# Constant products on TensorE, 128-row operands and a column-wise batch-norm in the opening of an audio-tower kernel

## The chip, the cores and the metric

The program runs on one core of a Trainium2 chip. The metric is the device time of one execution, in microseconds; the kernel before takes 446.3 us (median of three runs, 444.66 to 446.93). Lower is better.

## The reference

Everything is float32. `x` has 16 samples of 4 channels and 375 time steps. Three parts follow one another:

```
for i in range(9):                        # token part: dilated convolutions
    d = 2 ** i
    h = conv1d(x, conv_w[i], pad=2*d, dilation=d) + conv_b[i]
    h = relu(h) * scale[i] + shift[i]     # batch norm, scale = gamma*rsqrt(var+eps)
    x = x + h[:, :, :375]
h = transpose(conv1d(x, out_w) + out_b)   # (16, 375, 64)
h = h + attention(layernorm(h))           # 8 heads of 32, a gate, softmax over 375
h = h + ffn(layernorm(h))                 # 8 experts, signs of weights and inputs
```

The attention applies a second layer norm with its own scale and shift, three projections, a sigmoid gate and a final projection. The last part gates 8 experts per token, sums their weights, takes the sign of the sum and of the input, and multiplies the product by a scale. The kernel looks the signs of all 256 sums of experts up in a table that it builds itself.

## The kernel before, in words

Each engine runs its own list of instructions, written out by hand, and they meet through semaphores. There is an opening, and then a loop over the samples, unrolled, one step a sample.

**Opening.** The 16 samples and 4 channels lie together on 64 partitions (`BC`), the 375 time steps along the free axis. One convolution (`n` from 0 to 8) is six float32 products on TensorE (L451): three taps for each of two column cuts (0 to 188 and 188 to 375), whose results go to partitions 0 to 63 and 64 to 127. The trace has two records for each float32 product. VectorE does the first cut's bias and relu (L780), ScalarE the second's (L649). VectorE then forms the new `x` (L785) from `hr`, the scale `bn_s` and `xt`, which is the old `x` plus the shift, made by GpSimd (L990) while TensorE works. GpSimd also makes `bn_s` and `bn_t` for all nine convolutions at the start (L977 to L985). The new `x` lets the next convolution begin (semaphore `x_ready`).

In between, TensorE makes the table of expert sums: two products of 8 rows and 512 columns (`table_mm`, L425) behind each convolution but the first and the fifth. ScalarE turns them into signs (L635). Behind the fifth come the bias products (L458, L459). VectorE prepares weights behind its L785 (L791 to L830).

**From convolutions to tokens.** Nine products with `x` as the stationary operand (L480, 65 rows: the 64 and a row of ones) make the tokens of 16 samples, in three parts of 3, 6 and 7 samples. VectorE copies the first part, ScalarE the two others (L673). The variances follow (VectorE's L836 to L839), then GpSimd's powers (`deviations`, L996) and squares (`square_late`, L1008). VectorE normalises samples 0 to 2.

**First steps.** Steps are numbered from -2. Step -2 transposes sample 0 (L504, `tokT`), step -1 makes its projections (`q1 q0 k0 k1`, then gates and values), each by three products, ScalarE's copy (L690) and VectorE's remainder (L878). SyncE then moves `qk` into `stack` by eight transfers (L405), and step 0's scores (L601) wait for all of them through `stacked`. In front of that wait TensorE does 14 constant products (`WARM`, L613). In step 0 and later all engines work on three or four samples at once.

Two lines set what TensorE does beside this. `keep_busy(count)` issues products of a constant tile, 128 rows by 512 columns of f16, into an unused bank (L431). Before, its counts `OPEN` and `FILL` are all zero.

## Time and profile before

| | |
|---|---|
| median of three runs | 446.3 us |
| the profiled execution | 445.09 us |
| its span | 443.3 us |
| TensorE busy | 387.2 us, 87% |
| VectorE busy | 355.7 us, 80% |
| ScalarE busy | 333.6 us, 75% |
| GpSimd busy | 268.6 us, 61% |
| first scores product of step 0 begins | 75.00 us |
| HBM read, written | 26.95 MB, 2.58 MB |

The span is the time from the first to the last instruction of the profiled execution; the 1.8 us around it are start and end of the program. Busy shares are means over stages that have different limits, so the opening is read by itself, from the stretches and the order of time. In the rows below, PE is TensorE, PEld its weight load, DVE VectorE, ACT ScalarE, POOL GpSimd and SP SyncE. Where two engines end an item in the same stretch, the one that the next item waited for counts.

### The profile page before, as it was taken

To read this page: it belongs to the slowest core of one execution; us is meant where nothing else is said; L and a number is where in the kernel's file an instruction comes from. 1 tells how busy PE (TensorE), PEld (TensorE's weight loads), DVE (VectorE), ACT (ScalarE), POOL (GpSimd) and SP (SyncE) were. 2 spreads that over 40 slices of the span, in tenths; PEclk is the share of its full clock that TensorE was granted. 3 is DMA by queue.
4 is the path that set the end of the run, shared out by engine and by line. 5 is a ranking of instruction groups with operands and counts; after the bars stand their busy time and mean duration, and the time that the engine had idled before them with its cause. 6 is when DMAs were issued, how large, how long until landed. Compare 5 with 4: busy or idle time off the path is not lost.

```text
span 443.3 us, 9312 instructions
## 1 busy us (share of the span) xinstructions
PE 387.2 (87%) x3064; PEld 222.7 (50%) x3064; DVE 355.7 (80%) x853; ACT 333.6 (75%) x1046; POOL 268.6 (61%) x438
## 2 busy tenths in 40 slices
PE   1999984689899989999999999999999999987662
PEld 1434432234465645565555564656556565544562
DVE  3344743978899989999999999999999999987530
ACT  1344351799999988999999999999999989887000
POOL 3342458225657867677768676767777645556552
PEclk9999997899999999999999999999999999999556
DMA  7000047677694869595978787878868695941340
GB/s 156 5 1 1 0 59 82 87 147 102 130 190 146 122 169 147 151 147 172 120 190 121 186 141 169 148 157 168 147 176 128 164 146 164 133 151 55 101 150 9
DMA packets 29866, 54.71 MB, mean 123 GB/s; under 512 B 4361, under 2 KB 23129, under 8 KB 29818
## 3 DMA queue, kind: packets, MB, share of 16 engines
q1 hardware_dynamic: 22378, 28.38, 43.4%
q0 software_dynamic: 6912, 25.17, 17.7%
q10 hardware_dynamic: 528, 0.58, 0.6%
q8 instruction: 24, 0.39, 0.5%
q14 instruction: 24, 0.20, 0.2%
HBM read 26.95 MB, written 2.58 MB: 67 GB/s over the span
## 4 chain that ended last, share of the span: by engine, by line
POOL 43%; issue 23%; PE 17%; ACT 6%; DVE 5%; DMA 4%; SPq 1%; POOLq 1%; DVEq 0%
POOL entry L1048 8%; POOL vn L1023 6%; ACT probs L749 4%; PE scores L425 4%; PE scores L451 4%; POOL z L1036 3%; POOL st L1030 3%; POOL zsp L364 2%; DMA stack<-qk 2%; POOL yo L1068 2%; POOL yo L1066 2%; POOL zsg L1038 2%; PE scores L480 2%; POOL x L1032 2%; POOL cen L366 2%
## 5 line engine op out<-in xcount | busy, mean ns | idle before, releaser
L749 ACT ACTIVATE probs<-scores,mx 125x375 f32<-125x375 f32 x384 | 220.0, 588 | 32.0 <-DVE mx L936 29.9
L936 DVE TENSOR_REDUCE mx<-scores 125x1 f32<-125x375 f32 x384 | 189.0, 535 | 19.9 <-PE scores L601 18.5
L601 PE MATMUL scores<-stack 128*125 128x375 f16 x384 | 118.6, 349 | 15.8 <-ACT probs L749 8.1
L1023 POOL TENSOR_TENSOR vn<-vv,ri 125x128 f32<-125x128 f32 x96 | 38.2, 398 | 98.0 <-DVE ri L922 97.9
L601 PEld LDWEIGHTS scores<-stack 128*125 128x125 f16 x384 | 47.9, 137 | 76.0 <-ACT probs L749 51.1
L749 ACT ACTIVATION_READ_ACCUMULATOR probs<-scores,mx 125x1 f32 x384 | 84.2, 219 | 0.0
L904 DVE TENSOR_TENSOR entry<-entry,sgn 125x1024 f16<-125x1024 f16 x96 | 77.0, 819 | 5.8 <-DMA entry<-sign_table,idx 5.8
L583 PE MATMUL attend<-probs,vn 125*32 125x375 f32 x768 | 78.0, 494 | 2.0 <-POOL vn L1023 1.9
L564 PE MATMUL work<-ident,entry 125*128 125x125 f16 x768 | 62.2, 229 | 7.2 <-DVE entry L904 7.1
L564 PEld LDWEIGHTS work<-ident,entry 125*128 125x128 f16 x768 | 53.1, 105 | 14.4 <-DVE entry L904 10.5
L1048 POOL DMA_INDIRECT entry<-sign_table,idx x48 | 47.5, 990 | 18.0 <-issue 14.6
L878 DVE SCALAR_TENSOR_TENSOR qk<-work,qk 128x375 f16<-128x375 f32 x64 | 34.2, 535 | 5.9 <-ACT qk L690 5.9
L513 PE MATMUL work<-znT,wh 128*128 128x375 f16 x96 | 32.5, 339 | 7.3 <-DVE m L890 4.3
L690 ACT ACTIVATE qk<-work 128x375 f16<-128x375 f32 x64 | 32.6, 510 | 5.4 <-PE work L516 5.3
L514 PE MATMUL work<-znT,wl 128*128 128x375 f16 x96 | 32.1, 335 | 0.0
L583 PEld LDWEIGHTS attend<-probs,vn 125*32 125x32 f32 x768 | 16.8, 109 | 25.7 <-issue 18.7
L451 PE MATMUL scores<-xa,cw 64*64 64x188 f32 (+9 forms) x100 | 18.2, 504 | 9.1 <-DMA cp<-in_conv_p 6.0
L534 PE MATMUL work<-wfh,att 128*125 128x65 f32 x192 | 24.4, 279 | 0.0
L990 POOL TENSOR_SCALAR xt<-xa,bn_t 64x375 f32<-64x375 f32 x9 | 12.9, 1436 | 18.7 <-DVE xa L785 18.6
L513 PEld LDWEIGHTS work<-znT,wh 128*128 128x128 f16 x96 | 11.3, 118 | 24.5 <-ACT vv L705 9.2
L534 PEld LDWEIGHTS work<-wfh,att 128*125 128x125 f32 x192 | 23.5, 198 | 0.1
L996 POOL TENSOR_TENSOR stat<-stat,half 125x30 f32<-125x30 f32 (+3 forms) x5 | 17.1, 3429 | 9.9 <-DVE stat L839 9.9
(137 smaller groups left out, 627.3 us busy)
## 6 DMA issues: line engine op xcount, KB each, us to landing
stack<-qk SPq DMA_DIRECT2D x128, 187.5 KB, 6.3
out<-yo SPq DMA_DIRECT2D x16, 93.8 KB
sign_table<-table SPq DMA_DIRECT2D x1, 1024.0 KB, 8.4
entry<-sign_table,idx POOLq DMA_INDIRECT x48, 5.7
w<-in_w_in ACTq DMA_DIRECT2D x2, 256.0 KB, 5.2
cw<-in_conv_w SPq DMA_DIRECT2D x1, 384.0 KB, 6.6
ow<-in_out_w SPq DMA_DIRECT2D x1, 260.0 KB
bits<-in_c_bits SPq DMA_DIRECT2D x1, 128.0 KB
```

The source lines that it names most:

```text
L451: mm = pe.matmul(scores[BC * c:BC * c + BC, n % 2, 0, lo - cuts[c][0]:hi - cuts[c][0]], cw[:, n * TAPS + k, :], cur[0:BC, lo - sh:hi - sh] ...
L513: pe.matmul(o[:, 0:N], wh[:, col:col + 128], znT[:, src, :], start=True, stop=False)
L534: mm = pe.matmul(o[0:TP, (C + 1) * t:(C + 1) * (t + 1)], att[:, g, TP * t:TP * t + TP], wfh[:, g, :], start=False, stop=(g == HG - 1), ski ...
L564: mm = pe.matmul(pack[:, TP * t:TP * t + TP], entry[0:TP, t, 128 * k:128 * k + 128], ident[0:TP, 0:TP], start=(k == 0), stop=(k == 15), sk ...
L583: mm = pe.matmul(attend[32 * h:32 * h + 32, 0:N], vn[:, g % SLOTS, h, :], probs[:, g % SLOTS, h, :], start=(g % TT == 0), stop=(g % TT == ...
L601: pe.matmul(scores[0:TP, i // 2, i % 2, 0:N], slots[:, 0, i, hg, TP * t:TP * t + TP], slots[:, 1, i, hg, :], start=True, stop=True).then_i ...
L749: act.activation(probs[:, g % SLOTS, i, :], scores[0:TP, h % 2, i % 2, 0:N], ACT.Exp, scale=-1.0, bias=mx[:, g % SLOTS, i:i + 1], accum_ou ...
L878: dve.scalar_tensor_tensor(qk[:, 2 * (i // 2) + 1, i % 2, :], work[:, ring.bank(name), 0:N], (-SCALE if i < 2 else 1.0), qk[:, 2 * (i // 2 ...
L904: dve.tensor_tensor(e, e, signs.unsqueeze(2).to_broadcast([TP, C // 2 // LOW, PAIRS, LOW]), ALU.mult).then_inc(prod_ready, 1)
L936: dve.tensor_reduce(mx[:, k // 4 % SLOTS, k % 4:k % 4 + 1], scores[0:TP, k // 2 % 2, k % 2, 0:N], AX.X, ALU.min).then_inc(max_ready, 1)
L1023: pool.tensor_tensor(vn[:, g % SLOTS], vv[which][:, t, 128 * hg:128 * hg + 128].rearrange("p (h d) -> p h d", d=D), ri[:, g % SLOTS, :].un ...
L1048: pool.indirect_dma_start(entry[:, t, :], None, stored_table, bass.IndirectOffsetOnAxis(ap=idx[:, t:t + 1], axis=0)).then_inc(gathered[t], 16)
```

## The change

Six things change. (1) `OPEN` becomes 5 and `FILL` (8, 1, 1, 1, 2, 1, 1, 1, 2): constant products ahead of the first convolution and behind each one; three more behind the transposes of step -2, and four behind the product `k1` of step -1, while the count in front of the wait for the stacks goes from 14 to 4. (2) The operands of the convolutions are 128 rows high: `xa` is, and its rows 64 to 127 are set to one, `cw` is, and its rows 64 to 127 are set to zero. (3) The batch-norm constants are made by VectorE around one power on GpSimd, column 0 first and the eight others later, and VectorE makes the first `xt`. (4) ScalarE's loads of `w_in`, `ln_g` and `ln_b` go to SyncE's queue, and VectorE's preparation of weights moves back by one convolution in part. (5) Of each four stack transfers of sample 0, two are issued by SyncE and two by ScalarE. (6) The last square goes from ScalarE to GpSimd, between two powers.

The core of the diff, without context (a line of "..." stands for what is left out):

```diff
-OPEN = 0
-FILL = (0,) * BLOCKS
+OPEN = 5
+FILL = (8, 1, 1, 1, 2, 1, 1, 1, 2)

...
-WARM = 14
+WARM = 4

...
-        cw = sb("cw", [BC, BLOCKS * TAPS, BC])
+        cw = sb("cw", [128, BLOCKS * TAPS, BC])

...
-        xa = [sb(f"xa{i}", [BC + 1, N]) for i in range(2)]
+        xa = [sb(f"xa{i}", [128, N]) for i in range(2)]

...
-        bn_ready = sem("bn_ready")
+        bn_ready, bn_power, cw_set, ld_cp = sem("bn_ready"), sem("bn_power"), sem("cw_set"), sem("ld_cp")

...
+        def stack_rows(eng, dst, r, i):
+            part = 2 * i + (r % 2 if i else r // 2)
+            eng.dma_start(dst[D * r:D * r + D, i].rearrange("p h g n -> p h (g n)"),
+                          qk[:, part].rearrange("p g n -> p (g n)")).then_inc(stacked, 16)

...
-            sp.dma_start(cp[:], conv_p).then_inc(ld_conv, 16)
-            sp.dma_start(cw[:, TAPS:], conv_w[:, TAPS:]).then_inc(ld_conv_rest, 16)
+            sp.dma_start(cp[:], conv_p).then_inc(ld_cp, 16)
+            sp.dma_start(cw[0:BC, TAPS:], conv_w[:, TAPS:]).then_inc(ld_conv_rest, 16)
+            for r in range(2):
+                sp.dma_start(w32[C * r:C * r + C, :], w_in).then_inc(ld_win, 16)
+            for dst, src in ((lng, ln_g), (lnb, ln_b)):
+                sp.dma_start(dst[:], src).then_inc(ld_b, 16)
+            sp.dma_start(wf[:], w_fin).then_inc(ld_w, 16)
+            sp.dma_start(gb[:], gate_b).then_inc(ld_w, 16)
-            sp.dma_start(wf[:], w_fin).then_inc(ld_w, 16)
-            sp.dma_start(gb[:], gate_b).then_inc(ld_w, 16)

...
-                        for r in range(4):
-                            part = 2 * i + (r % 2 if i else r // 2)
-                            sp.dma_start(stack[1 - par][D * r:D * r + D, i].rearrange("p h g n -> p h (g n)"),
-                                         qk[:, part].rearrange("p g n -> p (g n)")).then_inc(stacked, 16)
+                        for r in range(2 if b == 0 else 4):
+                            stack_rows(sp, stack[1 - par], r, i)

...
-            pe.wait_ge(ld_conv, 32)
+            pe.wait_ge(ld_conv, 16)
+            pe.wait_ge(ones_set, 2)
+            pe.wait_ge(cw_set, 1)
+                    pe.wait_ge(cw_set, 2)

...
-                                       cw[:, n * TAPS + k, :], cur[0:BC, lo - sh:hi - sh],
+                                       cw[:, n * TAPS + k, :], cur[:, lo - sh:hi - sh],

...
-            pe.wait_ge(ones_set, 4)

...
-                    pe.matmul(part_bank(i, t), xa[BLOCKS % 2][:, t:N:TT], owc[:, lo:hi, :].rearrange("k b c -> k (b c)"),
+                    pe.matmul(part_bank(i, t), xa[BLOCKS % 2][0:BC + 1, t:N:TT], owc[:, lo:hi, :].rearrange("k b c -> k (b c)"),

...
+                    if at(s, -2):
+                        keep_busy(3)

...
+                        if at(s, -1) and name == QK[-1]:
+                            keep_busy(WARM)

...
-            act.dma_start(cw[:, 0:TAPS], conv_w[:, 0:TAPS]).then_inc(ld_conv, 16)
+            act.dma_start(cw[0:BC, 0:TAPS], conv_w[:, 0:TAPS]).then_inc(ld_conv, 16)
-            for r in range(2):
-                act.dma_start(w32[C * r:C * r + C, :], w_in).then_inc(ld_win, 16)
-            for dst, src in ((lng, ln_g), (lnb, ln_b)):
-                act.dma_start(dst[:], src).then_inc(ld_b, 16)
-            act.wait_ge(ld_conv, 32)
+            act.wait_ge(ld_cp, 16)

...
-            def square_last():
-                lo, hi = LATE[2]
-                act.activation(sq[:, lo:hi].rearrange("p b t c -> p (b t) c"),
-                               cen[:, lo:hi, :, 0:C].rearrange("p b t c -> p (b t) c"), ACT.Square).then_inc(ln_a, 1)

...
-                            square_last()
+                            for i, last in ((QK_FIRST, QK[1]), (1 - QK_FIRST, QK[3])):
+                                act.wait_ge(work_dve, ring.freed(last))
+                                for r in (2, 3):
+                                    stack_rows(act, stack[nxt], r, i)

...
-                dve.memset(xa[i][BC:BC + 1, :], 1.0).then_inc(ones_set, 1)
+                dve.memset(xa[i][BC:128, :], 1.0).then_inc(ones_set, 1)
-            dve.wait_ge(ld_conv, 32)
+            dve.wait_ge(ld_cp, 16)
+            dve.tensor_scalar(bn_s[:], cp[0:BC, 4, :], EPS, None, ALU.add).then_inc(bn_ready, 1)
+            def shifts(lo, hi, power, k):
+                dve.wait_ge(bn_power, power)
+                dve.tensor_tensor(bn_s[:, lo:hi], bn_t[:, lo:hi], cp[0:BC, 1, lo:hi], ALU.mult).then_inc(bn_ready, 1)
+                dve.wait_ge(bn_ready, k + 1)
+                dve.tensor_tensor(bn_t[:, lo:hi], bn_s[:, lo:hi], cp[0:BC, 3, lo:hi], ALU.mult).then_inc(bn_ready, 1)
+                dve.wait_ge(bn_ready, k + 2)
+                dve.tensor_tensor(bn_t[:, lo:hi], cp[0:BC, 2, lo:hi], bn_t[:, lo:hi], ALU.subtract).then_inc(bn_ready, 1)
+                dve.wait_ge(bn_ready, k + 3)
+            shifts(0, 1, 1, 1)
+            dve.wait_ge(ld_x, 16)
+            dve.tensor_scalar(xt[:], xa[0][0:BC, :], bn_t[:, 0:1], None, ALU.add).then_inc(shifted, 1)

...
-                if n == 1:
+                if n == 0:
+                    shifts(1, BLOCKS, 2, 4)
+                if n == 2:
-                if n == 2:
+                if n == 3:
-                if n == 3:
+                if n == 4:
-                if n == 4:
+                if n == 5:
+                    dve.wait_ge(w_high, 2)
+                    dve.scalar_tensor_tensor(wl[:, 0:q3i], w32[:, 0:q3i], lng[:, 0:1], wh[:, 0:q3i], ALU.mult,
+                                             ALU.subtract).then_inc(w_ready, 1)
+                if n == 5:
-                if n == 5:
-                    dve.wait_ge(w_high, 2)
-                    dve.scalar_tensor_tensor(wl[:, 0:q3i], w32[:, 0:q3i], lng[:, 0:1], wh[:, 0:q3i], ALU.mult,
-                                             ALU.subtract).then_inc(w_ready, 1)

...
-                    dve.wait_ge(ln_a, 2)
+                    dve.wait_ge(sq_done, 3)

...
-            pool.wait_ge(ld_conv, 32)
-            pool.tensor_scalar(bn_s[:], cp[0:BC, 4, :], EPS, None, ALU.add).then_inc(bn_ready, 1)
-            pool.wait_ge(bn_ready, 1)
-            pool.tensor_tensor(bn_t[:], bn_s[:], half[0:BC, 0:BLOCKS], ALU.pow).then_inc(bn_ready, 1)
-            pool.wait_ge(bn_ready, 2)
-            pool.tensor_tensor(bn_s[:], bn_t[:], cp[0:BC, 1, :], ALU.mult).then_inc(bn_ready, 1)
-            pool.wait_ge(bn_ready, 3)
-            pool.tensor_tensor(bn_t[:], bn_s[:], cp[0:BC, 3, :], ALU.mult).then_inc(bn_ready, 1)
-            pool.wait_ge(bn_ready, 4)
-            pool.tensor_tensor(bn_t[:], cp[0:BC, 2, :], bn_t[:], ALU.subtract).then_inc(bn_ready, 1)
-            pool.wait_ge(bn_ready, 5)
-            pool.wait_ge(ld_x, 16)
-            for n in range(BLOCKS):
+            pool.memset(cw[BC:128, 0:TAPS], 0.0).then_inc(cw_set, 1)
+            pool.wait_ge(cw_set, 1)
+            pool.memset(cw[BC:128, TAPS:], 0.0).then_inc(cw_set, 1)
+            pool.wait_ge(cw_set, 2)
+            for lo, hi in ((0, 1), (1, BLOCKS)):
+                pool.wait_ge(bn_ready, 1)
+                pool.tensor_tensor(bn_t[:, lo:hi], bn_s[:, lo:hi], half[0:BC, lo:hi], ALU.pow).then_inc(bn_power, 1)
+            pool.wait_ge(bn_ready, 7)
+            for n in range(1, BLOCKS):

...
-            for i in range(3):
-                deviations(*LATE[i], 3 + i)
+            deviations(*LATE[0], 3)
+            square_late(2)
+            deviations(*LATE[1], 4)
+            deviations(*LATE[2], 5)

```

Where the order changes, the rows of each engine's own list are shown, before and now. `work<-warm` is a constant product. TensorE, the start of its list before:

```order
L451 MATMUL scores<-xa,cw 64x188 [waits ld_x,ld_conv,warm_set]
L451 MATMUL scores<-xa,cw 64x187 x3
L451 MATMUL scores<-xa,cw 64x186
L451 MATMUL scores<-xa,cw 64x187
L451 MATMUL scores<-xa,cw 64x188 [waits ld_conv_rest,x_ready]
```

TensorE now, the same place, up to the second convolution's table products:

```order
L438 MATMUL work<-warm 128x512 [waits warm_set]
L438 MATMUL work<-warm 128x512 x4
L461 MATMUL scores<-xa,cw 64x188 [waits ones_set,cw_set,ld_x,ld_conv]
L461 MATMUL scores<-xa,cw 64x187 x3
L461 MATMUL scores<-xa,cw 64x186
L461 MATMUL scores<-xa,cw 64x187
L438 MATMUL work<-warm 128x512 x8
L461 MATMUL scores<-xa,cw 64x188 [waits cw_set,ld_conv_rest,x_ready]
```

The first convolution stands between five and eight constant products, and its wait no longer takes in the load of `cp`, which has a semaphore of its own (`ld_cp`).

GpSimd, from its second constant to the powers of the variances, before:

```order
L973 MEMSET num 128x1
L977 ISA
L977 TENSOR_SCALAR bn_s<-cp 64x9 [waits ld_conv,consts_set]
L979 TENSOR_TENSOR bn_t<-bn_s,half 64x9 [waits bn_ready]
L981 TENSOR_TENSOR bn_s<-bn_t,cp 64x9 [waits bn_ready]
L983 TENSOR_TENSOR bn_t<-bn_s,cp 64x9 [waits bn_ready]
L985 TENSOR_TENSOR bn_t<-cp,bn_t 64x9 [waits bn_ready]
L990 TENSOR_SCALAR xt<-xa,bn_t 64x375 [waits ld_x,bn_ready]
L990 TENSOR_SCALAR xt<-xa,bn_t 64x375 [waits x_ready] x8
```

GpSimd now, the same place:

```order
L996 MEMSET num 128x1
L998 MEMSET cw 64x192 [waits consts_set]
L1000 MEMSET cw 64x1536 [waits cw_set]
L1004 ISA
L1004 TENSOR_TENSOR bn_t<-bn_s,half 64x1 [waits bn_ready,cw_set]
L1004 TENSOR_TENSOR bn_t<-bn_s,half 64x8 [waits bn_ready]
L1008 TENSOR_SCALAR xt<-xa,bn_t 64x375 [waits x_ready,bn_ready]
L1008 TENSOR_SCALAR xt<-xa,bn_t 64x375 [waits x_ready] x7
```

Only the powers and eight of the nine `xt` stay on GpSimd, and two fills of `cw` come in front of them. The other small operations are now on VectorE.

SyncE, the stack transfers of sample 0 (the first four rows) and the first of sample 1, now; before there was `x3` in the second and fourth row:

```order
L327 DMA stack<-qk 32x4x750 [waits work_dve]
L327 DMA stack<-qk 32x4x750
L327 DMA stack<-qk 32x4x750 [waits work_dve]
L327 DMA stack<-qk 32x4x750
L327 DMA stack<-qk 32x4x750 [waits work_dve,stacked]
```

ScalarE now, at the copies of `q1 q0 k0 k1` of step -1; before, the square L678 stood where its four transfers are:

```order
L693 ACTIVATE qk<-work 128x375 [waits work_full] x4
L327 DMA stack<-qk 32x4x750 [waits work_dve]
L327 DMA stack<-qk 32x4x750
L327 DMA stack<-qk 32x4x750 [waits work_dve]
L327 DMA stack<-qk 32x4x750
L701 ACTIVATE gate<-work,gbh 128x375 [waits work_full]
```

ScalarE's share of the transfers can only be issued behind its copy of `k1`.

## Rows read from the trace of the kernel before

**Rows 1.** The page: TensorE's granted clock in 40 equal slices of the span.

```profile
PEclk9999997899999999999999999999999999999556
```

**Rows 2.** Stretches: length, busy us (items) PE PEld DVE ACT POOL, clock, DMA share, GB/s.

```profile
11.20:43.30 32.10, 32.09 (x120) 13.54 (x120) 14.56 (x32) 11.85 (x23) 11.67 (x8) 1.00 0.01 2
43.30:56.20 12.90, 12.90 (x24) 6.27 (x23) 8.63 (x27) 5.18 (x10) 5.04 (x3) 1.00 0.00 1
...
61.20:75.00 13.80, 7.11 (x37) 3.08 (x36) 5.67 (x15) 4.67 (x9) 11.03 (x3) 0.92 0.89 111
```

**Rows 3.** Order of time, products of 375 columns, in three places.

```profile
58.56 0.52 PE L516 MATMUL work<-one,add 128*128 128x375 f16 x1
58.87 0.52 PE L513 MATMUL work<-znT,wh 128*128 128x375 f16 x1
...
62.53 0.38 PE L513 MATMUL work<-znT,wh 128*128 128x375 f16 x1 [0.22 <-DVE qk L878]
...
150.50 0.33 PE L513 MATMUL work<-znT,wh 128*128 128x375 f16 x1
150.66 0.32 PE L514 MATMUL work<-znT,wl 128*128 128x375 f16 x1
```

**Rows 4.** Order of time, one convolution: start, us, engine, line, what.

```profile
15.28 2.14 PE L451 MATMUL scores<-xa,cw 64*64 64x188 f32 x12
...
17.35 1.22 PE L425 MATMUL scores<-ex,bits 8*128 8x512 f32 x1
...
17.46 0.40 DVE L780 TENSOR_SCALAR hr<-scores,cp 64x188 f32<-64x188 f32 x1 [1.84 <-PE scores L451]
...
17.96 0.60 DVE L785 SCALAR_TENSOR_TENSOR xa<-hr,bn_s,xt 64x375 f32<-64x375 f32 x1
...
19.35 2.14 PE L451 MATMUL scores<-xa,cw 64*64 64x188 f32 x12
```

**Rows 5.** Order of time: the stack transfers and what runs beside them.

```profile
61.16 27.35 SPq L405 DMA_DIRECT2D stack<-qk  x16
...
64.83 10.24 POOL L996 TENSOR_TENSOR stat<-stat,half 125x30 f32<-125x30 f32 x2 [2.77 <-DVE stat L839]
```

**Rows 6.** The chain of waits: the transfer that step 0 waits for.

```profile
65.78 9.18 DMA stack<-qk
```

**Rows 7.** The chain of waits at the start: start, us, what.

```profile
1.39 4.49 DMA cp<-in_conv_p
...
6.38 1.85 POOL bn_t L979
...
9.16 1.26 POOL xt L990
...
11.21 2.13 PE scores L451 x12
```

**Rows 8.** Transfers by line: KB, median us from issue to landing.

```profile
cw<-in_conv_w SPq DMA_DIRECT2D x1, 384.0 KB, 6.6
...
xa<-in_x SPq DMA_DIRECT2D x1, 93.8 KB, 2.7
```

**Rows 9.** Order of time, VectorE and GpSimd together, in the fifth convolution.

```profile
22.56 1.21 DVE L801 TENSOR_TENSOR owc<-ow,owc 65x1024 f32<-65x1024 f32 x1
22.73 2.14 POOL L990 TENSOR_SCALAR xt<-xa,bn_t 64x375 f32<-64x375 f32 x1 [2.85 <-DVE xa L785]
```

**Rows 10.** Order of time, from the token products to sample 0's transposes.

```profile
47.63 5.78 PE L480 MATMUL scores<-owc,xa 65*125 65x390 f32 x8
...
55.15 0.16 DVE L839 TENSOR_SCALAR stat<-stat 125x9 f32<-125x9 f32 x1
...
57.11 0.80 ACT L730 ACTIVATE znT<-work 128x750 f16<-128x750 f16 x1
```

**Rows 11.** The page's groups: busy us, mean ns, idle before and releaser.

```profile
L878 DVE SCALAR_TENSOR_TENSOR qk<-work,qk 128x375 f16<-128x375 f32 x64 | 34.2, 535 | 5.9 <-ACT qk L690 5.9
```

**Rows 12.** A stretch within step 0 before the clock fell, columns as in rows 2.

```profile
83.00:86.60 3.60, 1.59 (x8) 0.79 (x8) 3.60 (x8) 2.49 (x8) 0.98 (x3) 1.00 1.12 130
```

## The prediction

> **What bounds the kernel now.** I read the granted clock of the page first, then the stretches of the opening, then the order of time inside them, and last the chain of waits. The page puts the clock at 0.9 or more in nearly all slices [rows 1], and the stretches print 1.00 up to 56 us [rows 2]. The products contradict this. Around 58.6 us, products of 375 columns start 0.31 us apart, which is 1.2 GHz; at 150 us the same product starts 0.16 us behind the one before it, which is 2.4 GHz [rows 3]. The change comes at about 62.5 us (0.38 us for a product that took 0.52). So the column holds no reading before that, and TensorE spends the opening at the lower level. It does so although it is busy for 32.09 of 32.10 us and then for 12.90 of 12.90 [rows 2]. What it does in that time are products of 64, 8 and 65 rows; the clock went up once products of 128 rows came.
>
> In one convolution TensorE is the bound [rows 4]. Six products take from 15.28 to 17.35 us (2.07), the table's pair to 19.35 (2.00). The next x is there at 17.96 + 0.60 = 18.56 us, 0.79 us before TensorE takes it up. Behind the opening comes a transfer: the stacks are issued from 61.16 us and step 0's scores begin at 75.00, at the end of the 9.18 us wait for the last one [rows 5, 6]. The sixteen DMA engines are busy for 0.89 of that stretch [rows 2]. From 75 us on the instructions and their order stay as they are, 368 us that I leave alone.
>
> **The change, term by term.** The sum is made against the profiled execution, 445.1 us. I take it that the clock is raised early and held, and price the rest at 2.4 GHz. A constant product of 512 columns costs 0.427 us at the lower level and 0.214 us at the upper, by the spacing in [rows 3] times 512/375.
>
> *Start of the second convolution: 11.21 us before [rows 7].* TensorE no longer waits for cp, which landed at 5.88 us (1.39 + 4.49). x is issued at about 0.7 us and takes 2.7 [rows 8], so it is there at 3.4 us. Five constant products at the lower level take 2.1 us, from 1.4 to 3.5, and hide in that. The first convolution runs from 3.6 to 5.7 us, then come eight constant products: 3.4 us at the lower level, 1.7 at the upper. TensorE is then busy with 128-row products without a gap from 1.4 us on, and the clock should rise within this stretch; I put the end of the eight at 7.9 us, between 7.0 and 9.1. Beside it stands the batch-norm. The load of w_in is out of the first microseconds, so cp should land near 4 us; 5.88 is the other end. One column of the power costs little beside 1.85 us for nine [rows 7]; taking 0.5, with four small VectorE operations, xt at 0.4, L780 and L785, x is there 3.1 us after cp, at 7.1 us (9.0 at the other end). GpSimd's fill of cw, 1536 elements, has no row: by the cheapest row, VectorE's fills at about 1 ns an element, 1.5 us; by xt's 1.26 us for 375 elements, 5.0 us, which would hold the power up to 6.7 us and add 2 us. I take the first, since nothing is read in a fill. cw's other 384 KB took 6.6 us and landed at 8.85 [rows 8], with w_in beside it; without w_in it comes earlier. Second convolution at 8.1 us: **-3.1 us**, between -2.0 and -4.2.
>
> *Eight convolutions, 32.2 us before (11.21 to 43.37).* At the upper level the six products take 1.03 us and the pair 1.00, and with one constant product TensorE is busy for 2.25 us. This is no longer the end of it. The ring through VectorE is: products 1.03 plus 0.17 to the reader, L780 and its gap 0.5, L785 0.6, and 0.1 back to TensorE, 2.4 us. Padding rows costs nothing: a product streams columns. GpSimd's xt, 1.26 us behind x, is needed 1.64 us behind it, so it stays hidden except beside a long VectorE operation: beside L801 it took 2.14 us [rows 9]. That turns into a wait of about 0.6 us once and 0.4 us once more (beside the 768-column remainder). The fifth convolution has the bias products, 1.3 us, and two constants: 2.85 us. VectorE's moved preparations fit but for 0.2 us. Sum: 2.4, 2.45, 2.4, 2.85, 3.0, 2.8, 2.3 and, for the short last one, 2.1 us: 20.3 us, **-11.9 us**. If nothing but TensorE's halved share counted it would be 18; with every L990 at 2.14 us, 24.
>
> *Tokens to q: 17.8 us before (43.37 to 61.16).* TensorE's 12.9 us halve. ScalarE's 5.18 us of copies and signs [rows 2] come next, and put znT at about 8.8 us behind the start instead of 14.5 [rows 10]. But VectorE was free only at 55.3 us, 11.9 behind the start, and of its way only the first three products, 1.2 us, get shorter. So it is free 10.8 us behind the start, and two remainders of 0.54 us [rows 11] end at 11.9. The three constant products behind the transposes lie in ScalarE's copy of znT. I take 12.0: **-5.8 us**, between -7.2 (VectorE hidden too) and -2.5 (clock lost, below).
>
> *Stacks: 13.8 us.* Eight transfers of 187.5 KB, 1.5 MB. Two queues shorten the issuing, but ScalarE's first transfer waits for the copy of k1, by when SyncE's two have only begun to move. The Trainium skill has a rule against this part ("DMA: Bandwidth & Descriptors", Issuing engines are not separate DMA queues): transfers started by different engines run on the same sixteen DMA engines, and only issue time is saved. By that rule the term is nil; the busy share of 0.89 with one queue agrees. Rows alone bound it: nil, or, if the second queue made the engines fill their 11 us of data with a third less, -3.5 us. I take 0. ScalarE pays 2.6 us of issuing in place of a square of 1.0 us, with 10 us until it is needed. GpSimd's last two powers, 10.24 us, ended with the stacks at 75.07 us [rows 5]; the square put in front of them (1.8 us) and their earlier arguments leave them level with the stacks again, and GpSimd's first product for step 0 is wanted some 4 us later. **0 us**.
>
> *Step 0 and after.* The clock fell to 0.50 in the wait for the stacks before, and will again: 0 us, between -1.5 and +1.5.
>
> Sum: -3.1 - 11.9 - 5.8 = -20.8 us, 445.1 to 424.3 us. The runs of before have their median 1.2 us above the profiled execution, which I add in part: **425 us**.
>
> **The rivals.**
> *The clock falls again in the token products.* They have 65 rows, the kind beside which it stayed down, with a gap while signs are waited for; in [rows 12] it fell behind a stretch with 1.59 of 3.60 us busy. Against it: whether such products hold a clock already up no row shows. The seven-sample tiles, the transposes, the constants and the q products at 1.2 GHz cost 2.3 + 0.3 + 0.6 + 0.9 us, less 0.8 that VectorE hides: +3.3, 428 us.
> *It falls midway through the convolutions.* Their table products have 8 rows, and one constant product is little. Four slow convolutions (+6), and the tokens as before with their constants (+6): 437 us.
> *The second queue does speed the stacks up:* 421.5 us.
> *Slower: the clock does not rise.* Then the operands' height changes nothing and the constants are work on the path. Convolution two starts at 3.6 + 2.1 + 3.4 = 9.1 us (-2.1), ten constants stand in TensorE's own list (+4.3), the three at step -2 add 0.4: +2.6, 448 us. It decides from where no product starts 0.16 us behind a 375-column one before step -1. For it speaks that 45 us of full business did not raise the clock; against it that 128-row products did, within 5 us of 57.96.
> A rule of the Trainium skill ("TensorE: Matmul & The Clock Gate", Why this matters for your kernels) says that TensorE kept busy gets its full clock. By that rule the opening would run at 2.4 GHz already and the change would end like this last rival; the spacing of 0.31 us disagrees, so the rule moves none of its 3 in 100.
>
> **How the numbers follow.** Raised and held 0.52, lost in the tokens 0.22, lost in the convolutions 0.10, faster stacks 0.12, slower 0.03, and 0.01 for a gain that all but vanishes. The likeliest case gives 425 us, by its own bounds 421 to 430. To hold the time 8 times in 10 the range takes in the second and the fourth case and a late fill or load: 419 to 432 us. A difference under 0.5% cannot be told from none. Faster 0.96, within 0.5% 0.01, slower 0.03.
>
> **What would show it.** Conv products that start a next stage about 1.05 us on, from the second convolution; a period of 2.3 to 3.0 us; in the list of waits L785 behind xt now and then; the second convolution near 8 us, the tokens near 28, the first scores near 54. It would be wrong if six products still took 2.07 us, if xt or the first power ended the waits of each convolution, or if the stretch from q to the scores differed from 13.8 us by over 1.

## The result

The changed kernel takes 426.9 us (median of 4 runs, 426.05 to 428.21) against 446.6 us (4 runs) before, a ratio of 0.957 with a 95% interval of 0.953 to 0.961. The forecast was 425 us, within 419 to 432. A ratio leaves out executions over 1.5% slower than the fastest of the same kernel; medians and lists take in all of them. The profiled execution has a span of 424.2 us against 443.3, so 19.1 us are to be found in it.

The page of the changed kernel, its span, TensorE's row and its clock; slices are 10.6 us:

```profile
span 424.2 us, 9359 instructions
...
PE 374.7 (88%) x3084; PEld 217.3 (51%) x3084; DVE 357.5 (84%) x861; ACT 332.8 (78%) x1045; POOL 269.3 (63%) x437
...
PEclk9995859999999999999999999999999999999756
```

The same in stretches, cut where the opening's stages meet (columns as in [rows 2]; the clock column says nothing ahead of the first change that the trace holds, here the fall at 30.0 us): up to the second convolution, the convolutions, tokens to q, the stacks, the rest.

```profile
0.00:7.70 7.70, 6.26 (x25) 2.53 (x25) 4.92 (x17) 1.90 (x3) 4.28 (x11) 1.00 0.68 145
7.70:28.10 20.40, 20.30 (x131) 9.48 (x131) 14.71 (x32) 12.43 (x25) 11.63 (x8) 1.00 0.21 34
28.10:44.30 16.20, 15.82 (x42) 7.29 (x41) 9.74 (x29) 6.94 (x15) 9.25 (x5) 0.58 0.00 1
44.30:58.10 13.80, 5.98 (x30) 2.65 (x30) 5.67 (x15) 3.76 (x8) 13.04 (x5) 0.72 0.89 111
58.10:424.20 366.10, 326.39 (x2859) 195.34 (x2859) 322.50 (x768) 307.80 (x997) 231.04 (x411) 0.96 0.70 140
```

Set against before, stage by stage:

| from, to | before | changed | difference | forecast |
|---|---|---|---|---|
| start, second convolution | 11.2 | 7.7 | -3.5 | -3.1 |
| second convolution, tokens | 32.2 | 20.4 | -11.8 | -11.9 |
| tokens, first stack transfer | 17.8 | 16.2 | -1.6 | -5.8 |
| first stack transfer, first scores | 13.8 | 13.8 | 0.0 | 0 |
| first scores, end of the span | 368.3 | 366.1 | -2.2 | 0 |

Three things stand out. The gain lies in the opening's convolutions, in the size forecast. The tokens gave little: their clock reads 0.58. And 2.2 us come from a stretch with the same instructions in the same order.

The end of the first convolution, in order of time (start, us, engine, line, what): the eight constants and the second convolution.

```profile
5.76 2.05 PE L438 MATMUL work<-warm 128*128 128x512 f16 x8
...
7.74 1.17 PE L461 MATMUL scores<-xa,cw 128*64 128x188 f32 x12
```

From the first of the eight to the convolution it is 1.98 us. All of them at 1.2 GHz would take 3.4 us, at 2.4 GHz 1.7, so the clock rose early among them, about 6.1 us. The third convolution, in order of time, answers to [rows 4]:

```profile
10.22 1.17 PE L461 MATMUL scores<-xa,cw 128*64 128x188 f32 x12
...
11.32 0.69 PE L432 MATMUL scores<-ex,bits 8*128 8x512 f32 x1
...
11.43 0.41 DVE L801 TENSOR_SCALAR hr<-scores,cp 64x188 f32<-64x188 f32 x1 [1.36 <-PE scores L461]
...
11.94 0.60 DVE L806 SCALAR_TENSOR_TENSOR xa<-hr,bn_s,xt 64x375 f32<-64x375 f32 x1
...
12.38 0.39 PE L438 MATMUL work<-warm 128*128 128x512 f16 x1
...
12.70 1.17 PE L461 MATMUL scores<-xa,cw 128*64 128x188 f32 x12
```

From the six products to the table's pair it is 1.10 us (2.07 before), from the pair to the constant product 1.06, and from that 0.32 to the next convolution: 2.48 us. The products now have 128 rows, and take about half as long.

The tokens, and then the products of q and k, answer to [rows 10] and [rows 3]:

```profile
29.23 0.69 PE L432 MATMUL scores<-ex,bits 8*128 8x512 f32 x1
...
29.77 0.81 PE L432 MATMUL scores<-ex,bits 8*128 8x512 f32 x1
...
30.52 5.78 PE L489 MATMUL scores<-owc,xa 65*125 65x390 f32 x8
...
42.30 0.52 PE L525 MATMUL work<-znT,wl 128*128 128x375 f16 x1
42.61 0.52 PE L527 MATMUL work<-one,add 128*128 128x375 f16 x1
...
44.29 0.33 PE L524 MATMUL work<-znT,wh 128*128 128x375 f16 x1 [0.16 <-DVE qk L901]
44.46 0.32 PE L525 MATMUL work<-znT,wl 128*128 128x375 f16 x1
```

The clock fell at 30.0 us, 1.9 us behind the first token product (28.11) and with TensorE busy: the eight token records take 5.78 us, to the hundredth what they took before. Products of 375 columns start 0.31 us apart until 43.6 us and 0.17 afterwards.

### The profile page after: what moved, and what is told of

The parts are those of the page before. It is cut to its first block, busy times and chain, and to the rows that moved or that the text cites. A ratio compares the mean times of both kernels' runs of the same rounds, so it can differ in the third digit from the quotient of the medians.

```text
span 424.2 us, 9359 instructions
## 1 busy us (share of the span) xinstructions
PE 374.7 (88%) x3084; PEld 217.3 (51%) x3084; DVE 357.5 (84%) x861; ACT 332.8 (78%) x1045; POOL 269.3 (63%) x437
## 4 chain that ended last, share of the span: by engine, by line
POOL 44%; issue 24%; PE 14%; ACT 7%; DVE 6%; DMA 4%; POOLq 1%; ACTq 0%; DVEq 0%
POOL entry L1068 8%; POOL vn L1043 7%; ACT probs L752 4%; POOL z L1056 3%; POOL st L1050 3%; DMA stack<-qk 3%; POOL zsp L370 2%; PE scores L461 2%; POOL yo L1086 2%; POOL zsg L1058 2%; POOL yo L1088 2%; PE work L438 2%; PE scores L489 2%; POOL x L1052 2%; POOL cen L372 2%
## 5 line engine op out<-in xcount | busy, mean ns | idle before, releaser
L959 DVE TENSOR_REDUCE mx<-scores 125x1 f32<-125x375 f32 x384 | 189.1, 536 | 19.4 <-PE scores L612 18.0
L594 PE MATMUL attend<-probs,vn 125*32 125x375 f32 x768 | 77.1, 488 | 2.0 <-POOL vn L1043 1.7
L545 PE MATMUL work<-wfh,att 128*125 128x65 f32 x192 | 23.2, 271 | 0.0
L545 PEld LDWEIGHTS work<-wfh,att 128*125 128x125 f32 x192 | 22.3, 189 | 0.1
L945 DVE RECIPROCAL ri<-rs 125x4 f32<-125x4 f32 x96 | 16.2, 168 | 6.8 <-ACT probs L752 5.3
L527 PE MATMUL work<-one,add 128*128 128x375 f16 x64 | 21.6, 338 | 0.0
L701 ACT ACTIVATE gate<-work,gbh 128x375 f32<-128x375 f32 x32 | 18.7, 585 | 2.5 <-issue 2.5
```

Of the source, the lines that this page charges most:

```text
L545: mm = pe.matmul(o[0:TP, (C + 1) * t:(C + 1) * (t + 1)], att[:, g, TP * t:TP * t + TP], wfh[:, g, :], start=False, stop=(g == HG - 1), ski ...
L594: mm = pe.matmul(attend[32 * h:32 * h + 32, 0:N], vn[:, g % SLOTS, h, :], probs[:, g % SLOTS, h, :], start=(g % TT == 0), stop=(g % TT == ...
L959: dve.tensor_reduce(mx[:, k // 4 % SLOTS, k % 4:k % 4 + 1], scores[0:TP, k // 2 % 2, k % 2, 0:N], AX.X, ALU.min).then_inc(max_ready, 1)
```

## The experiments

The theory: constants behind the first convolution raise the clock, operands of 128 rows and the single constants hold it through the convolutions, and the 65-row token products let it go. The rivals: constants alone do it, rows alone do it, the fall comes from a gap and not from the rows, and the second queue or the moved square has a part in the gain.

All runs are listed in the table at the end of this section. e1 to e4 ran on one chip, e5 to e8 on another and e9 to e12 on a third, where the kernel before took 445.1, 447.1 and 446.0 us; a difference of 1 to 2 us between such groups says little.

**e1: rows alone.** Operands of 128 rows and all else as changed, no constants.

```diff
-OPEN = 5
-FILL = (8, 1, 1, 1, 2, 1, 1, 1, 2)
+OPEN = 0
+FILL = (0,) * BLOCKS
...
-                    if at(s, -2):
-                        keep_busy(3)
...
-                        if at(s, -1) and name == QK[-1]:
-                            keep_busy(WARM)
```

> The changed kernel without any constant product (opening count 0, all counts behind the convolutions 0, none at steps -2 and -1 but the four ahead of the stacks); operands of 128 rows, batch-norm, loads and queues as changed. Theory A (the burst of eight is what raises the clock): six products take 2.07 us in all nine convolutions, a period of 4.07 us; the second convolution starts at 7.1 us, the tokens near 39, the first scores near 71, about 441 us. Rival B (operands of 128 rows alone raise it): six products take 1.1 us from the third or fourth convolution on, the tokens start before 32 us, 427 to 431 us.

Measured: 441.8, 442.0, 441.4 and 433.2 us. The profiled execution, one of the three near 442, in order of time:

```profile
11.13 2.14 PE L461 MATMUL scores<-xa,cw 128*64 128x188 f32 x12
13.20 1.21 PE L432 MATMUL scores<-ex,bits 8*128 8x512 f32 x1
```

2.07 us for six products of 128 rows, as with 64: rows as such cost and save nothing. The first scores start at 70.83 us (71 expected). But one run in four is 8 us shorter. Its execution has no trace; that the clock rose within its convolutions is the likely reading, not a shown one. So theory A holds for most executions, and not for all.

**e2: constants alone.** The convolutions read 64 rows again.

```diff
-                                       cw[:, n * TAPS + k, :], cur[:, lo - sh:hi - sh],
+                                       cw[0:BC, n * TAPS + k, :], cur[0:BC, lo - sh:hi - sh],
```

> The changed kernel, but the convolutions read 64 rows of their operands again; all constant products stay. Theory A (the eight raise the clock, the rows hold it): up at about 6 us as in the changed kernel, down again within the convolutions, then six products of 2.07 us and a period near 4.5 us; 436 to 444 us. Rival B (the constants alone do both): the same opening as the changed kernel, 427 us.

Measured: 442.9 us, ratio to before 0.995 (0.992 to 0.998). The second, third and fourth convolution in the profiled execution:

```profile
9.28 1.52 PE L461 MATMUL scores<-xa,cw 64*64 64x188 f32 x12
...
12.11 1.17 PE L461 MATMUL scores<-xa,cw 64*64 64x188 f32 x12
...
15.55 2.13 PE L461 MATMUL scores<-xa,cw 64*64 64x188 f32 x12
```

The clock did rise behind the eight constants, at 10.0 us and not at 6 as expected; at 13.5 us it was down again, with the same constants that stand in the changed kernel. The only difference is the operands' height. Constants without rows gain 2.1 us on the kernel before, with the new batch-norm included, since at 1.2 GHz each is 0.54 us on TensorE's path.

**e3: the burst of eight alone.** No constant behind the eight other convolutions.

```diff
-FILL = (8, 1, 1, 1, 2, 1, 1, 1, 2)
+FILL = (8, 0, 0, 0, 0, 0, 0, 0, 0)
```

> The changed kernel with the eight constant products behind the first convolution, and none behind the eight others. Theory A (once up, the 128-row convolutions hold the clock by themselves, and a constant product is then 0.1 us a convolution on TensorE's path): period 2.36 us in place of 2.48, tokens start near 27.3 us instead of 28.3, 426 us. Rival B (one constant product each is needed): down within the convolutions, period 4.07 us from there, 432 to 440 us.

Measured: 426.6, 429.6, 433.4 and 440.5 us. The profiled execution is the fastest. In it the clock stayed up to 30.3 us, and the fourth convolution starts 2.37 us behind the third:

```profile
10.25 1.17 PE L461 MATMUL scores<-xa,cw 128*64 128x188 f32 x12 [0.15 <-DVE xa L806]
...
12.62 0.70 PE L461 MATMUL scores<-xa,cw 128*64 128x188 f32 x6
```

So theory A's period is right, and its claim that rows hold the clock by themselves is borne out by the fastest execution only; the others are up to 14 us longer. The mean granted clock of the four runs falls with their times: 0.937, 0.928, 0.920, 0.895. That the clock fell within the convolutions of the three others is inferred from this; they have no trace. One constant a convolution costs 0.11 us and seems to buy steadiness: the changed kernel's ten runs (the four above and e9's six) lie between 426.1 and 431.2 us.

**e4: token products of 128 rows.**

```diff
-        owc = sb("owc", [BC + 1, B, C + 1])
+        owc = sb("owc", [128, B, C + 1])
...
+            pool.memset(owc[BC:128], 0.0).then_inc(owc_set, 1)
...
-                    pe.matmul(part_bank(i, t), xa[BLOCKS % 2][0:BC + 1, t:N:TT], owc[:, lo:hi, :].rearrange("k b c -> k (b c)"),
+                    pe.matmul(part_bank(i, t), xa[BLOCKS % 2][:, t:N:TT], owc[:, lo:hi, :].rearrange("k b c -> k (b c)"),
```

> The changed kernel with the token products of 128 rows as well (rows 65 to 127 of owc filled with zero by GpSimd at the start). Theory A (65 rows let the clock fall at 30 us): the clock stays up through the tokens, from the tokens' start to q 12.0 us in place of 16.0, first scores near 54.2 us, 423 us. Rival B (the gap while signs are waited for lets it fall, whatever the rows): it falls near 30 to 33 us as before, 427 us.

Measured: 425.5 us, where 423 was expected. The clock held through the tokens and q. The token products, the first of q, and where TensorE goes on with k, in order of time:

```profile
30.25 2.31 PE L490 MATMUL scores<-owc,xa 128*125 128x390 f32 x6
...
36.24 1.94 DVE L364 TENSOR_TENSOR zn<-cen,stat 125x192 f32<-125x192 f32 x1
...
37.05 0.32 PE L528 MATMUL work<-one,add 128*128 128x375 f16 x1
...
40.37 0.99 DVE L903 SCALAR_TENSOR_TENSOR qk<-work,qk 128x375 f16<-128x375 f32 x2
...
40.97 0.49 PE L525 MATMUL work<-znT,wh 128*128 128x375 f16 x1 [3.12 <-DVE qk L903]
...
41.26 0.52 PE L526 MATMUL work<-znT,wl 128*128 128x375 f16 x1
```

Six token records in 2.31 us, 0.38 each, where eight took 5.78 (0.72 each). The gap while signs are waited for is still there (it ends at 32.77 us, released by ScalarE's sign) and did not let the clock fall, which answers rival B. The other traces agree. With token products of 65 rows and the clock up at their start (changed, e3, e5, e8, e9) it fell 1.9 to 4.7 us behind that start, before the last of them; with 128 rows (e4, e7, e10, e11, e12) it was still up behind the last of them. In e4 it fell at 39.4 us, in TensorE's wait for VectorE, and was up again at 46.1, so the products of k start 0.31 us apart. Yet the stretch is 13.3 us and not the 12.0 forecast. TensorE has q ready near 37.7 us and VectorE takes it up at 40.37: it normalises sample 1 first, and beside GpSimd's squares two of the seven operations take 1.29 and 1.94 us in place of 0.35. The forecast had VectorE's way in it, but not that GpSimd's squares fall onto it once TensorE is early. In the time of the whole kernel the gain cannot be told from none: the ratio is 0.957 (0.953 to 0.962), and 0.957 (0.953 to 0.961) for the changed kernel.

**e5: one queue.** ScalarE's four transfers back on SyncE.

```diff
-                        for r in range(2 if b == 0 else 4):
+                        for r in range(4):
...
-                                for r in (2, 3):
-                                    stack_rows(act, stack[nxt], r, i)
```

> The changed kernel with all eight stack transfers of sample 0 issued by SyncE, as before; all else as changed. Theory A (the sixteen engines set the pace of the stacks): from the first issue to the first scores 13.8 us, as with two queues, 427 us. Rival B (the second queue saves issue time or makes the engines move more): 14.5 us or more, 428 us or above. Rival C (ScalarE's 2.6 us of issuing held it up): ScalarE's gates come 2 us earlier, and the time falls by up to 1 us.

Measured: 427.7 us. Issue and first scores in order of time:

```profile
43.72 27.32 SPq L327 DMA_DIRECT2D stack<-qk  x16
...
57.54 1.51 PE L612 MATMUL scores<-stack 128*125 128x375 f16 x4 [8.32 <-DMA stack<-qk]
```

13.82 us from the first issue to the first scores, against 13.84 with two queues and 13.84 before: theory A. ScalarE's first gate does start earlier, 1.9 us behind the first issue in place of 3.7, but the time is no shorter for it, so rival C is out too. The Trainium skill's rule ("DMA: Bandwidth & Descriptors", Issuing engines are not separate DMA queues), that the engines behind the queues are the same sixteen, agrees.

**e6: sample 1 normalised later.** e4, and VectorE's seven operations for sample 1 behind the remainders of q and k.

```diff
-            for b in range(2):
-                for part in range(1, 5):
-                    normalise(dve, b, b, part)
+            for part in range(1, 5):
+                normalise(dve, 0, 0, part)
...
                     deviation_args(*LATE[1], 4)
+                    for part in range(1, 5):
+                        normalise(dve, 1, 1, part)
```

> Token products of 128 rows (as in e4), and VectorE normalises sample 1 behind the remainders of q and k in place of in front of them. Theory A (with the clock held, VectorE's way sets the start of the stacks; beside GpSimd's squares its normalising of sample 1 took 4.9 us): from the tokens' start to the first stack issue 10.8 us in place of 13.3 in e4, first scores near 52.8 us in place of 55.3, 423 us against 425.5. Rival B (GpSimd's powers, which end later against the stacks now, take the place): the first scores come earlier and step 0 gives it back, 425 us.

Measured: 423.1 us (421.4 to 425.1), as theory A has it. The profiled execution is the slowest: its clock was down from 25.3 to 32.2 us, so its first scores come at 55.56. It fell there just before the last convolution, with the 128 rows and the single constants in place: they do not hold the clock in every execution. e7, which has the same edit, shows the stretch with the clock up: 10.9 us from the tokens to the first stack issue (10.8 expected).

**e7: constants through the wait.** e6, with 26 constants ahead of the stacks' wait.

```diff
-                                for _ in range(WARM):
+                                for _ in range(26):
```

> As e6, with 26 constant products in place of 4 ahead of the wait for the stacks, so that the clock is up when step 0's scores begin. Theory A (VectorE sets the pace of step 0: maxima and the table): the first products of step 0 start 0.16 us apart in place of 0.31, and from the first scores to the end it still takes 366 to 369 us. Rival B (the cold start of step 0 costs): that stretch gets 2 us shorter or more, 421 us.

Measured: 423.4 us (422.0 to 424.9), the same as e6. In order of time:

```profile
38.87 26.85 SPq L327 DMA_DIRECT2D stack<-qk  x12
...
52.79 0.85 PE L613 MATMUL scores<-stack 128*125 128x375 f16 x4
53.48 0.32 PE L525 MATMUL work<-znT,wh 128*128 128x375 f16 x1
53.64 0.32 PE L526 MATMUL work<-znT,wl 128*128 128x375 f16 x1
```

The products of step 0 start 0.16 us apart from its first moment, and from there to the end it takes 367.3 us, within the 366 to 369 of theory A. A warm start of step 0 brings nothing that can be seen.

**e8: the kernel before with TensorE's part alone.** The edits of (1) and (2) in before: `OPEN`, `FILL`, both `keep_busy` calls, `WARM`, the heights of `xa` and `cw` and their fills.

```diff
-OPEN = 0
-FILL = (0,) * BLOCKS
+OPEN = 5
+FILL = (8, 1, 1, 1, 2, 1, 1, 1, 2)
...
-                                       cw[:, n * TAPS + k, :], cur[0:BC, lo - sh:hi - sh],
+                                       cw[:, n * TAPS + k, :], cur[:, lo - sh:hi - sh],
```

> The kernel before with TensorE's part of the change alone: constant products with the changed counts and convolution operands of 128 rows; batch-norm on GpSimd, loads, square and stacks as before. Theory A (the parts add up: only the start of the second convolution is later): it starts near 11.2 us as before, the convolutions then take 2.5 us each, first scores near 61.5 us, 430.5 us. Rival B (the long wait for the first shift between the constants and the second convolution lets the clock fall again): products of 2.07 us from there, 440 us or more.

Measured: 431.6 us, ratio 0.965 (0.961 to 0.969). The chain of waits (start, us, what):

```profile
1.40 4.19 DMA cp<-in_conv_p
...
10.84 1.17 PE scores L454 x12
...
13.39 1.10 PE scores L454 x12
```

The second convolution starts at 10.84 us, 3.1 us later than in the changed kernel, and the convolutions take their 2.5 us. The first scores start at 58.76 us and not at 61.5: here the clock held until 35.9 us, half through the tokens; why longer than in the changed kernel stays open. TensorE's part gains 15.6 us on its chip (447.1 before), where e5, the changed kernel but for the second queue, gains 19.4; batch-norm with the loads is worth some 3, as e1, which has them and no constants, is 3.5 us below before on its chip. The last square is on ScalarE here and all transfers are SyncE's, and the stacks take 13.86 us: neither has a part in the gain.

**e9 to e12: on one chip.** e9 is the changed kernel, e10 the kernel of e7. e11 adds rows to the table's products, e12 then leaves out the single constants.

```diff
-                pe.matmul(table_bank(i)[:, :], bits8[D * r:D * r + E, 128 * hp:128 * hp + 128], ex[D * r:D * r + E, j, :],
+                pe.matmul(table_bank(i)[:, :], bits8[D * r:D * r + D, 128 * hp:128 * hp + 128], ex[D * r:D * r + D, j, :],
...
+            pool.memset(ex[:], 0.0).then_inc(ex_set, 1)
...
-FILL = (8, 1, 1, 1, 2, 1, 1, 1, 2)
+FILL = (8, 0, 0, 0, 0, 0, 0, 0, 0)
```

> The changed kernel itself, on the chip of the three others, for their comparison and for the scatter of its opening. Theory A (when the clock rises and falls in the opening differs from execution to execution): 426 to 429 us, and the stretch from the first scores to the end again within 366 to 369 us, so that the 2.2 us by which it was shorter than before in the first profile need not come again. Rival B (the change shortens step 0 by 2 us): 366 us again.

> The kernel of e7 again (token products of 128 rows, sample 1 normalised later, 26 constant products ahead of the wait for the stacks). Theory A (it is faster than the changed kernel by what the stacks start earlier): first scores near 52.8 us, 423 us, 3 to 5 us below the changed kernel. Rival B (the gain was the chip's): within 1 us of it.

> As e10, and the table's products read 32 rows in place of 8 (rows 8 to 31 of each part of bits and ex are zero). Theory A (rows are what counts, in these products too): the clock stays up through all convolutions in every execution, the slowest run lies within 2 us of the fastest, 422.5 us. Rival B (products of 8 and of 32 rows are alike to the clock, and pairs side by side lose nothing): as e10, with its scatter. The cost of the rows themselves is nil under both: the pair takes 1.04 us.

> As e11, with the eight constant products behind the first convolution and none behind the eight others, as in e3. Theory A (32-row table products hold the clock without constants): a period of 2.36 us, the scatter of e3 (426.6 to 440.5 us) is gone, 421.5 us. Rival B (they do not): the clock falls within the convolutions in some executions, 425 to 438 us.

Measured: 429.1, 422.0, 422.3 and 421.3 us. e10 is 7.1 us below e9, more than the 3 to 5 expected: 5.4 us of it in the traces lie ahead of the first scores, and 1.9 behind them. In e9 the clock was again down in the tokens (its stretch from the tokens to the first stack issue):

```profile
28.40:44.30 15.90, 15.68 (x41) 7.33 (x40) 9.72 (x29) 6.84 (x14) 9.14 (x5) 0.57 0.00 1
```

The table's products of e12 cost what those of 8 rows did (start to start 0.53 us within the pair), with a period of 2.37 us:

```profile
10.05 1.17 PE L462 MATMUL scores<-xa,cw 128*64 128x188 f32 x12
11.15 0.69 PE L433 MATMUL scores<-ex,bits 32*128 32x512 f32 x1
...
11.68 0.59 PE L433 MATMUL scores<-ex,bits 32*128 32x512 f32 x1
...
12.42 1.17 PE L462 MATMUL scores<-xa,cw 128*64 128x188 f32 x12
```

e3 and e12 both have no single constants: with 8-row table products four runs lie 13.9 us apart, with 32-row ones (and the later edits) six lie 1.7 us apart. e11 by itself decides nothing: its six runs lie within 1.7 us, and five of e10's six, with 8 rows, within 1.2. e12 speaks for theory A; it is not shown, since e12 also has the edits of e4, e6 and e7 and ran on another chip. e12 has the lowest median, 7.8 us below the changed kernel on the same chip (medians 421.25 and 429.07).

| run | us, all runs | tokens start | first stack issue | first scores | from there to the end |
|---|---|---|---|---|---|
| before | 446.3, 444.7, 446.9, 446.9 | 43.4 | 61.2 | 75.0 | 368.3 |
| changed | 426.1, 428.2, 427.3, 426.5 | 28.1 | 44.3 | 58.1 | 366.1 |
| e1 | 441.8, 442.0, 441.4, 433.2 | 39.2 | 57.0 | 70.8 | 369.1 |
| e2 | 440.9 to 448.3 (10 runs) | 43.5 | 61.3 | 75.2 | 367.1 |
| e3 | 426.6, 433.4, 440.5, 429.6 | 27.7 | 42.8 | 56.6 | 368.2 |
| e4 | 424.9, 426.0, 425.0, 427.9 | 28.1 | 41.4 | 55.3 | 367.8 |
| e5 | 427.4, 428.1, 427.3, 432.5 | 28.8 | 43.7 | 57.5 | 368.0 |
| e6 | 425.1, 423.0, 421.4, 423.1 | 29.8 | 41.6 | 55.6 | 367.7 |
| e7 | 422.0, 424.9, 424.5, 422.2 | 28.0 | 38.9 | 52.8 | 367.3 |
| e8 | 431.1, 437.1, 432.1, 430.2 | 31.2 | 44.9 | 58.8 | 370.4 |
| e9 | 426.3 to 431.2 (6 runs) | 28.4 | 44.3 | 58.2 | 368.7 |
| e10 | 421.2 to 424.9 (6 runs) | 28.0 | 38.9 | 52.8 | 366.8 |
| e11 | 421.2 to 422.9 (6 runs) | 28.2 | 39.1 | 53.0 | 368.0 |
| e12 | 419.9 to 421.6 (6 runs) | 27.5 | 38.6 | 52.5 | 366.8 |

The four columns of times are from the profiled execution, the first of the runs in the lists of four of e1 to e8 and of the changed kernel.

## Why the prediction was right or wrong

**The clock column against the products.** Right, and it decided the forecast: TensorE spent the opening at 1.2 GHz though it was busy, and products of 128 rows brought 2.4 GHz. e1 and e2 show that neither part does it dependably alone. The rule of the Trainium skill ("TensorE: Matmul & The Clock Gate", Why this matters for your kernels) that a busy TensorE gets its full clock fits the convolutions of the changed kernel. It fits neither its tokens nor the kernel before, and there the measurement decides: 15.82 us of 16.20 busy with the clock at 0.58, and 32.09 us of 32.10 busy with 2.07 us for six products.

**Start of the second convolution, -3.1 us.** Measured -3.5. The clock rose at 6.1 us, among the eight constants, which ended at 7.74 us (7.9 forecast). What ended this stage was the last constant, not x. The unknown costs came out at their lower ends: cp is read at 3.88 us (4 forecast), the fill of 1536 elements took 1.38 us on GpSimd (1.5 forecast), the power of one column 0.6 us (0.5), x was ready at 7.05 us (7.1 forecast).

**Eight convolutions, 20.3 us.** Measured 20.4, but the step on what ends them was wrong. It put the end on the ring through VectorE, at 2.4 us. What TensorE has to do in one convolution of the changed kernel is 2.48 us, by 1.10 + 1.06 + 0.32 in the rows above, since each stage on TensorE took 0.06 us or more over its halved time, and TensorE is the bound in the chain of waits. The ring is 2.37 us, as e3 and e12 show without the single constants. The two slow xt, of 2.14 and 1.94 us, came where they were forecast, but their waits, put at 0.6 and 0.4 us, were nil and 0.34: the first was not waited for at all, the second by VectorE. That the sum fits is in part luck. From start to start the eight convolutions took 2.48, 2.48, 2.48, 3.02, 2.48, 2.65, 2.37 and 2.41 us; the sixth was forecast 0.5 us too long, and the plain ones, the fifth and the last 0.03 to 0.3 too short.

**Tokens to q, 12.0 us.** This is the step that failed: 16.2 us. The clock did not hold, the case with the chance of 0.22 and the price of 3.3 us. The term was 4.2 us too small, and e4 divides that: with rows alone added the clock held and the stretch took 13.3 us, so the lost clock cost 2.9 us. It fell in e9 too, with 15.9 us for the stretch. What failed in the working is that I let the products before the tokens vouch for the clock in them. The other 1.3 us would have been missing with the clock held as well, since VectorE's normalising was priced as before while GpSimd's squares now ran beside it; e7, without that overlap, has 10.9.

**Stacks, 0 us.** Right to 0.02 us, with one queue or two (e5). GpSimd's powers ended at 57.7 us, level with the first scores at 58.1, as forecast.

**Step 0 and after, 0 us.** Measured -2.2 in the first profile, outside my bound of 1.5. Fourteen profiled executions with the same instructions there lie between 366.1 and 370.4 us, and the changed kernel itself gave 366.1 and 368.7. So the traces show scatter of this size and no effect of the change. In e7 the clock was up at the start of step 0 and the stretch took 367.3 us, so that start does not account for it. What sets it stays open.

The total was near by luck, because two misses of opposite sign met: +4.2 us in the tokens and -2.2 in the rest, with -0.3 in the start and the convolutions together. 425 was the number of the case with the clock held; the case that came was the first rival's, at 428.

## What to carry to other kernels

Read TensorE's clock from the spacing of products whose columns are known, stage by stage, and do not let a busy share or a clock column stand for it; where float32 products of few rows fill an opening, try zero rows up to 128: they cost nothing here, and with constant products among them they halved the convolutions, which neither did dependably alone. When one engine is made twice as fast, price the engine next to it by what now runs beside it. Where the clock holds in some executions and not in others, time several runs: four of e3 spread over 14 us.

## What the runs showed of the hardware

- Six float32 products of 188 columns take 2.07 us at 1.2 GHz and 1.10 at 2.4, whether they have 64 or 128 rows (before, e1, e2, changed kernel). The table's pair, from its first product to the constant behind it, takes 1.06 us with 8 rows (changed kernel) and with 32 (e11).
- TensorE, busy from 11.2 to 56.2 us with products of 64, 8 and 65 rows, stayed at 1.2 GHz; with 128-row operands in the convolutions and constants among them it stayed at 2.4 GHz from 6.1 to 30.0 us (changed kernel). In e6 it fell at 25.3 us with the same products.
- In the five traces with token products of 65 rows and the clock up at their start it fell 1.9 to 4.7 us behind that start (changed, e3, e5, e8, e9); with 128 rows it was up until the last of them had run (e4, e7, e10, e11, e12).
- The same program's clock history differs from execution to execution: the fall came at 30.0 us in one trace of the changed kernel and at 30.7 in another (e9). e3 took 426.6, 429.6, 433.4 and 440.5 us at mean granted clocks of 0.937, 0.928, 0.920 and 0.895.
- A VectorE operation of 0.35 us took 1.29 and 1.94 us beside GpSimd's squares (e4), and GpSimd's xt of 1.23 us took 2.14 beside VectorE's L824, as in [rows 9].
- The column of the granted clock prints 1.00 until the first change that the trace holds, also where the products' spacing says 1.2 GHz.
